# Attention: maxima of tile n ahead of the side products of tile n-1 on VectorE, and one query product a tile later

### What does this kernel compute?

```python
x = layernorm(x + rwkv_attention(x))
# cross-attention, no heads: 2048 queries against 1601 keys
x1, x2 = layernorm(x)*g1+b1, layernorm(ctx)*g2+b2
q, k, v = x1@Wq+bq, x2@Wk+bk, x2@Wv+bv
attn = softmax(q @ k.T / 16, axis=-1)
x = layernorm(x + (attn @ v) @ Wo + bo)
# feed-forward: quantised rows, ternary w1 and w2, depthwise conv over 3 tokens, silu
h = silu(conv3(quant(x) @ ternary(w1).T))
x = layernorm(x + quant(h) @ ternary(w2).T)
```

### What was edited?

VectorE's call for the side products of tile n-1 moves behind the maxima and the bias of tile n. The second chunk's query products (j = 1) are computed in tile 2 in place of tile 1. A wait is added ahead of the ternary weights, since the mean that they use is now made shortly before on the same engine.

```diff
     for j in range(1, NCH):
         for i in range(2):
-            plan[(TPC * (j - 1) + 1, 5 + 2 * i)] = [("qk", j, i)]
+            plan[(2 if j == 1 else TPC * (j - 1) + 1, 5 + 2 * i)] = [("qk", j, i)]
...
                 if n >= 3:
                     pv_out(n - 3)
 
-                if n:
-                    sides(n - 1)
                 if t == 2 and 0 < j < NCH:
                     pv_moments(j - 1)
...
                         last = largest(n, q)
                     then(last)
                     exponent_bias(n)
+                if n:
+                    sides(n - 1)
...
                 if n == TPC + 1:
+                    eng.wait_ge(S["wmean_read"], 1)
                     then(ts(w2raw, w2raw, ffs[:, 5:6], ALU.mult, RND, ALU.add))
```

### Where does the old version spend its time?

How to read it: one execution, slowest core, us unless ns; L and a number is a source line. 1 busy time by engine, 2 the same in 40 slices (tenths; PEclk the granted TensorE clock), 3 DMA queues, 4 the chain that set the end, 5 groups by cost and what they waited for, 6 DMA issues and landing times.

```text
span 565.3 us, 6943 instructions
## 1 busy us (share of the span) xinstructions
PE 436.7 (77%) x2365; PEld 260.8 (46%) x2365; DVE 441.0 (78%) x900; ACT 327.1 (58%) x497; POOL 264.1 (47%) x224
## 2 busy tenths in 40 slices
PE   0869989998899889999797996999895805622770
PEld 0655445554465445654364564566453602222660
DVE  4899878988978898998675876765665785997793
ACT  4675764565557556553854356355554444975564
POOL 7201988778677867561423475722222300006610
PEclk9989999999999999999898997999998956965695
DMA  8905000000010000212737525642422402000013
GB/s 240 363 5 186 1 1 0 2 1 0 0 39 0 1 0 2 37 59 91 149 70 124 93 64 99 120 100 61 98 62 61 97 1 37 1 0 0 1 39 111
DMA packets 84200, 34.19 MB, mean 60 GB/s; under 512 B 72640, under 2 KB 81985, under 8 KB 84164
## 3 DMA queue, kind: packets, MB, share of 16 engines
q1 hardware_dynamic: 84164, 33.74, 24.4%
HBM read 13.81 MB, written 2.10 MB: 28 GB/s over the span
## 4 chain that ended last, share of the span: by engine, by line
DVE 35%; PE 28%; ACT 15%; issue 11%; POOL 8%; DMA 2%; ACTq 0%; DVEq 0%; POOLq 0%
PE ps L1301 28%; DVE reg L815 15%; DVE reg L1077 3%; POOL reg L495 3%; ACT reg L699 2%; DVE stats L821 2%; POOL reg L455 2%; POOL reg L396 2%; DMA reg<-reg 2%; ACT reg L523 1%; ACT xres L795 1%; DVE xres L815 1%; ACT xres L615 1%; DVE reg L1223 1%; DVE reg L1245 1%
## 5 line engine op out<-in xcount | busy, mean ns | idle before, releaser
L1301 PE MATMUL ps<-reg 128*128 128x512 f16 (+2 forms) x880 | 199.3, 386 | 17.2 <-ACT reg L650 6.6
L1301 PEld LDWEIGHTS ps<-reg 128*128 128x128 f16 (+2 forms) x880 | 111.7, 129 | 103.3 <-ACT reg L667 9.2
L483 POOL TENSOR_TENSOR reg<-reg 128x1601 f16<-128x1601 f32 x16 | 51.9, 3241 | 110.7 <-ACT reg L705 110.7
L1301 PE MATMUL ps<-vals,reg 128*128 128x257 f16 (+1 forms) x624 | 79.9, 282 | 6.3 <-ACT reg L699 6.1
L1301 PE MATMUL ps<-keysT,reg 128*128 128x512 f16 (+2 forms) x320 | 69.6, 336 | 12.1 <-DVE xres L815 9.1
L699 ACT ACTIVATE reg<-ps,reg 128x512 f32<-128x512 f32 x64 | 32.8, 596 | 67.2 <-DVE reg L812 67.2
L1301 PEld LDWEIGHTS ps<-vals,reg 128*128 128x128 f16 (+1 forms) x624 | 60.6, 100 | 23.8 <-issue 10.5
L815 DVE SCALAR_TENSOR_TENSOR reg<-ps,ffc,reg 128x511 f32<-128x511 f32 (+2 forms) x56 | 45.2, 823 | 29.9 <-ACT reg L601 23.5
L424 POOL TENSOR_SCALAR reg<-reg 128x512 f32<-128x512 f32 x64 | 40.1, 627 | 55.6 <-ACT reg L650 51.3
L815 DVE SCALAR_TENSOR_TENSOR reg<-ps,reg 128x512 f32<-128x512 f32 x64 | 43.3, 678 | 20.2 <-issue 9.4
L1301 PE MATMUL ps<-reg,w1q 128*128 128x512 f16 (+1 forms) x160 | 35.2, 361 | 25.1 <-DMA reg<-reg 20.8
(11 more groups left out here) (165 smaller groups left out, 676.7 us busy)
## 6 DMA issues: line engine op xcount, KB each, us to landing
xres<-in_x SPq DMA_DIRECT2D x4, 512.0 KB, 5.3
out<-xres SPq DMA_DIRECT2D x4, 512.0 KB, 2.9
reg<-in_xw SPq DMA_DIRECT2D x1, 1280.0 KB, 7.5
xres<-in_ctx SPq DMA_DIRECT2D x1, 1152.0 KB
reg<-in_xT SPq DMA_DIRECT2D x2, 514.0 KB, 7.9
reg<-in_xT SPq DMA_DIRECT2D x2, 513.0 KB, 3.9
reg<-in_WkT SPq DMA_DIRECT2D x1, 1024.0 KB, 7.8
reg<-in_WvT SPq DMA_DIRECT2D x1, 1024.0 KB, 9.9
```

Source lines behind the costliest of these rows:

```text
L483: eng.tensor_tensor(p16[:, b, 1, 0:TK], p32[:, b], p16[:, b, 0, 0:TK], ALU.subtract).then_inc(S["p_lo"], 1)
L1301: return eng.matmul(out_, lhsT, rhs, start=start, stop=stop, skip_group_check=loose)
```

### How long did it take before?

| what | us |
|---|---|
| median of three runs | 567.2 (566.96 to 567.36) |
| the profiled execution | 567.11, span 565.3 |
| TensorE matmul busy | 436.7 (77%) |
| VectorE busy | 441.0 (78%) |
| ScalarE busy | 327.1 (58%) |
| GpSimd busy | 264.1 (47%) |

### What was predicted before the run?

It took the late attention stage to be bound by a VectorE-ScalarE ring: 5.8 us plus 3.1 gives 8.9, at most 9.6 up to 444, plus up to 2 (tile 12, tail) and 0 to 1 (query): 556 us, range 551.5 to 562.

### Did it help?

The kernel now needs 2.5% less time.

| | before | after |
|---|---|---|
| median | 567.28 us (566.96 to 569.05) | 553.52 us (552.06 to 554.15) |
| profiled execution | 567.11, span 565.3 | 554.15, span 552.4 |
| TensorE matmul busy | 436.7 (77%) | 436.3 (79%) |
| VectorE busy | 441.0 (78%) | 450.3 (82%) |

The ratio is 0.9748 (95% interval 0.972 to 0.9776): 13.8 us less by the medians, 12.9 by the spans. No engine has less work, and both kernels have 6943 instructions. In the chain that ended last TensorE now has 38% of the span (28% before) and VectorE 29% (35%).

What follows compares the result with a forecast made beforehand.

Steps and rivals of the forecast that it cites:

- The ring holds TensorE up: Late in the attention stage VectorE and ScalarE work in one closed ring and TensorE waits for it; 3.1 us leave it.
- From tile 13 to 15, 26.4 us shrink to TensorE's 20.6: Exponentials of tiles 13 and 15, 26.4 us apart, come to two tiles at TensorE's pace, 20.6, which gives 5.8 us.
- 3.1 us more for tile 13's own side products: Side products run ahead of tile 13's maxima leave the ring: 3.1 us on top of 5.8, sum 8.9.
- up to 2 us: What tile 12 gains before, together with the tail behind 444 us, may add up to 2 us.
- The open time as a bound, 9.6 us up to 444: TensorE is busy 38.4 of 48 us from 396 to 444, so the gain up to 444 is at most 9.6.
- Tiles 6 to 11 gain little: In tiles 6 to 11 TensorE is nearly full, so they gain little; no size given.
- The query product, 0 to 1 us: One tile later it skips a 3.0 us DMA wait, but TensorE reaches the first weighting before its transposed weights: 0 to 1.
- The tail only shifts: The tail after tile 15 should only shift.
- The way to be slower, a side product's bank left too late: TensorE's next scores need a bank read after the maxima; VectorE 3 us late in five tiles: about 570 us; slower 0.04.

### Why was the prediction right, and where a step of it missed?

**Main cause.** In tiles 11 to 15 of the old kernel VectorE finished the side products of the last tile before it took the maxima of the new one. So a closed ring ran from ScalarE's exponentials and its copies of the hidden products through VectorE's side products and maxima back to the exponentials, and TensorE waited 9.1 us for exponentials between 396 and 444 us. Behind the longest wait, 6.07 us, it also ran at a granted clock of 0.50, which cost some 1.7 us more. With the maxima first, the side products run beside the exponentials, and in tiles 11 to 15 the exponentials keep to TensorE's own pace. The exponentials of tiles 10 and 15 moved from 62.5 to 51.8 us apart, 10.7 of the 12.9 us of span. With the new order alone, the query product left in place, the kernel took 555.45 us; with the query product moved alone 567.19; with the new order only from tile 11 on 554.50.

**The ring holds TensorE up: right.** The chain of waits, which had gone between VectorE and ScalarE, stays on TensorE for 64.45 us in one piece, and TensorE is busy for 41.7 of 42.0 us from 396 to 438.

**From tile 13 to 15, 26.4 us shrink to TensorE's 20.6: right.** Measured: 20.56. These two tiles carry the most. With the old order put back in 14 and 15 alone, the kernel took 559.06 us and tile 15's exponentials fell 6.0 us further behind tile 10's. VectorE has other work to do in the ring there: the moments of four tiles for a LayerNorm (tile 14) and the scales by which rows are quantised (tile 15), the latter behind a 2.06 us ScalarE normalisation.

**3.1 us more for tile 13's own side products: the step that missed.** Its exponentials did come earlier, by 6.0 us, but not because its own side products went: from tile 12 to 13 the exponentials took 10.0 us before and 10.7 after. With the old order in tile 13 alone, its exponentials were 3.0 us late, tile 14's only 0.2, and the kernel took 554.4 us, against 553.5 with the new order everywhere. The reason is time in hand: in the new kernel tile 13's exponentials start at 401.39 us, and TensorE needs the first bank that they read only for the second piece of the next scores, which start at 405.12. A plain tile's old ring, 10.0 us, also fits TensorE's 10.3. What moved tile 13 was tiles 11 and 12, which had taken 13.9 and 12.2 us and now take 10.3 each. Tile 11 had such row scales in the ring too, behind a 2.06 us ScalarE normalisation, and tile 12 a rounding step of the quantised rows, 1.69 us on ScalarE and 0.68 on VectorE. The prediction had tile 11 among those that gain little and tile 12 in an "up to 2 us" with the tail. With the old order in 11 and 12 alone 2.1 us came back between tiles 10 and 15 (557.24 us in all, of which 1.45 lie ahead of the first tile). That the forecast of 556 came within 2.5 us is in part luck: the 3.1 us counted in tile 13 did not come, and the 3.6 us of tile 11 were not counted.

**The open time as a bound, 9.6 us up to 444: too low.** From the first scores of tile 12 to the end of the last attention product TensorE took 65.5 us before (384.85 to 450.35) and 54.1 after (384.46 to 438.57), 11.4 less. The bound had idle time alone. Behind the wait of 6.07 us the lower clock stretched two groups of products and the start of the next from 1.86 us (432.36 to 434.22 after) to 3.59 (435.97 to 439.56 before).

**Tiles 6 to 11 gain little: right up to tile 10, wrong for 11.** Tiles 5 to 10 gave 1.4 us, most of it at tile 6, whose maxima no longer stand behind 1.4 us of query side products. Tile 11 gave 3.6 us (13.9 to 10.3): TensorE was busy throughout there, so the late exponentials showed as no wait yet, but they used up the time in hand, and the first wait, 1.65 us at 398.13, was for the bank of tile 12's exponentials.

**The query product, 0 to 1 us: right, and 0.** TensorE gave up a wait of 3.04 us for the query's DMA and got one of 3.44 us for the first transposed weights. The move alone gave a ratio of 0.9984, with an interval (0.9968 to 1.0) that reaches no change. With the new order in place it was worth nothing either: tile 3's exponentials came 26.2 us behind tile 0's with the query product left where it was and 26.5 with it moved.

**The tail only shifts: nearly.** From tile 15's exponentials to the end of the span it took 131.5 us before and 130.4 after.

**The way to be slower, a side product's bank left too late: real, but small.** The forecast had VectorE's last read about 1 us ahead of TensorE's first scores of the next tile. In the trace VectorE's last side-product operation of tile 14's round ends at 414.32 (413.57 and 0.75) and TensorE's next scores start at 415.40, 1.1 us later. The bank of a hidden product was the tighter one. In tile 15 TensorE started one at 423.74, right behind VectorE's read, some 0.3 us behind its own pace. The same wait was 0.49 us in the kernel before, 0.40 with the old order in tile 13 alone and 0.99 with the old order in tiles 11 and 12. The 570 us that the forecast named for this way count 3 us once; 3 us in each of five tiles would be 15.

### What carries over to other kernels?

On an engine that runs in program order, put the short work that opens the next tile's long path ahead of the work that merely finishes the last one; it adds no instructions. Price such a change by the period between tiles against the pace of the engine that should be full, not by adding up the moved instructions: a late tile is free as long as it stays inside the time in hand, and tiles in which other work sits in the ring are where the time is lost. After it, look at the next owner of a bank, since the work that was put back now leaves its bank later.

### What did the runs show of the hardware that was not expected?

VectorE's busy time rose by 9.3 us with the same 900 instructions. Most of it lies in three groups of operations on SBUF that now fall in part beside GpSimd's subtraction. The 128x1024 ones of the rounding step rose from 3.5 to 6.6 us in all and the 128x4 ones of the moments from 2.7 to 6.3; both have one input. The 128x256 ones with two inputs rose from 5.0 to 8.0: four of them took 4.63 us at 393.57, beside the subtraction of 394.37 to 397.92, and 1.66 us before. The timeline of the kernel after, VectorE and GpSimd: the same 128x1024 operation that took 0.68 us before takes 2.25, and ends 0.5 us after GpSimd's 3.25 us (384.10 to 387.35).

```profile
384.10 3.25 POOL L483 TENSOR_TENSOR reg<-reg 128x1601 f16<-128x1601 f32 x1 [7.04 <-ACT reg L705]
...
385.64 2.25 DVE L812 TENSOR_SCALAR reg<-reg 128x1024 f32<-128x1024 f32 x1 [0.30 <-ACT reg L623]
```

The timeline of the kernel before, the same pair: GpSimd had ended at 392.13, 2 us before VectorE came.

```profile
388.87 3.26 POOL L483 TENSOR_TENSOR reg<-reg 128x1601 f16<-128x1601 f32 x1 [10.68 <-ACT reg L705]
...
394.11 0.68 DVE L812 TENSOR_SCALAR reg<-reg 128x1024 f32<-128x1024 f32 x1
```

In tile 6 a 128x4 operation of the moments stretched in the same way, to 1.98 us (320.81 to 322.79; GpSimd 319.51 to 322.76). The Trainium skill, "SBUF — State Buffer", section "Who interferes with whom", says that GpSimd's ports are one of VectorE's two pairs and that, when VectorE works in a two-port mode, whoever issues first keeps the shared pair for its whole instruction while the other stands still. The trace agrees: GpSimd came first, and VectorE's 0.68 us became 2.25 and ended just behind GpSimd. In tiles 12 to 15 VectorE had room for it, and TensorE stayed full. With the old order in tiles 11 and 12 it had not: a 128x1 operation of the bias took 1.71 us in place of 0.22, and TensorE then waited 0.99 us for a bank.

Moving TensorE's wait did not save its slow restart either. Here is the busy time by stretch, behind the wait in the kernel before and then after; the column after the busy times is the granted clock, and 0.50 is its lower level, 1.2 GHz, right behind 3.0 and 3.4 us without work. It does not always fall at once: with the new order only from tile 11 on, behind the same wait of 3.42 us, it was 1.00 for the first 1.3 us and 0.55 for the next 2.2.

```profile
272.30:275.00 2.70, 2.63 (x7) 1.01 (x8) 2.46 (x12) 1.57 (x3) 0.90 (x1) 0.50 0.64 145
```

```profile
276.90:279.00 2.10, 2.08 (x13) 1.52 (x13) 2.06 (x4) 2.10 (x2) 1.58 (x1) 0.50 0.24 58
```
